# VectorE splits all seven table chunks, ScalarE builds two chunks of one-hots, and three buffer sets replace two

## The chip, the core and the metric

The kernel runs on one core of a Trainium2 chip. The core has TensorE (PE, matrix multiplications; its weight loads are listed as PEld), VectorE (DVE), ScalarE (ACT) and GpSimd (POOL), which run their own instruction streams and meet through semaphores, and a SyncE queue (SP) that issues DMAs. The metric is device time in microseconds (us), the median of several runs; lower is better.

## The reference

Embedding bags: 512 bags, 32 features, up to 20 ids per bag and feature, and a table of 12500 rows of 64 float32 for each feature. For each bag and feature the rows of the first `lengths` ids are added up.

```python
B, F, V, L, E = (512, 32, 12500, 20, 64)
flat = tables.reshape(F * V, E)
offs = jnp.arange(F)[None, :, None] * V
emb = flat[ids + offs]
mask = (jnp.arange(L) < lengths[..., None]).astype(emb.dtype)
pooled = jnp.einsum('bfle,bfl->bfe', emb, mask)
out = jnp.nan_to_num(pooled.reshape(B, F * E))
```

## The kernel before

The 32 features are divided. The first 19 (M) are **counted**: the whole table of a feature is loaded in order and multiplied by a matrix of counts. The other 13 are **gathered**: row by row with indirect DMAs of GpSimd.

**Counted features.** The table of a feature lies in SBUF as 128 partitions x 98 rows (J), in 7 chunks of 14 rows. A row id is p * 98 + j. For the counts, an id is written as a one-hot of p and a one-hot of j, and their product, summed over the lookups by TensorE, counts how often a bag asks for (p, j). A half of the bags (h = 0, 1) has 43 groups of 6 bags: 42 of them in 7 stages of 6 groups, and a single one ahead. So a feature has 14 stages, and a stage has 3 slots (pairs of groups). VectorE makes the one-hots: in `onehots` one instruction for p of a whole stage (L794, two operands in SBUF) and one for j of each group (L796, one operand in SBUF and two scalars a partition), 6 a stage; `single` does the group ahead (L780, L782). TensorE multiplies them in `count` (L569) into a pair of PSUM banks, ScalarE copies the pair into the counts (`save_counts`, L511), and TensorE in `multiply` (L578) multiplies counts by table rows, 28 matmuls a stage, into `sums`. There are 2 pair banks (SETS) and 2 sets of one-hots (AHEAD): VectorE starts a stage when the stage two before it has been counted. In `phase`, the products of one half run between the counts of the next; the second half of a feature needs a chunk's parts ready from its stage 7 + c on.

**Parts of the table.** float32 rows are multiplied as three bfloat16 parts. The high part is the upper 16 bits, copied by ScalarE (`save_high`, L524). For chunks 1, 3, 4 and 6 VectorE subtracts it from the table (`cut_rest`, L803: `remains`, two operands in SBUF), ScalarE rounds that to the middle part (`save_cut_middle`, L536), and VectorE subtracts once more for the low part (`cut_low`, L808, two operands in SBUF). For chunks 0, 2 and 5 the difference is made in PSUM instead: ScalarE copies the chunk into a bank pair `rest` (`copy_chunk`, L519), TensorE subtracts with a negated unit matrix (`take_away`, L597), ScalarE saves the middle part (`save_middle`, L528), TensorE subtracts again, and ScalarE saves the low part (`save_low`, L532). Which step is done in which slot or stage is written out by hand (PARTED_AT, HIGH_AT, MIDDLE_AT, PARTED_BY_VECTOR); each engine takes its steps in that order.

**Gathered features.** The 13 features x 512 bags are 52 tiles of 128 bags, sorted by length. GpSimd first scatters their records (52 indirect DMAs, L439), then gathers: in `gather` one indirect DMA for each row of a tile (L464, 537 in all), into 8 buffers. VectorE adds up a tile in `add_rows` (L850, L853, both with two operands in SBUF, and the reduction L856), one tile every 13/3 stages. The sums of four tiles are cleaned and then stored by `put` (L474, four indirect DMAs of GpSimd). `put` stands among the gathers of the next body of 8 tiles, and `add_rows` for the first of each four tiles waits until the four sums made eight tiles earlier are stored:

```python
if b and k % SLOTS == 0:
    dve.wait_ge(gathered_stored[k // SLOTS], 16 * SLOTS * b)
```

```python
for k in range(tiles):
    if not first and k % SLOTS == PUT_AT:
        put(b - 1, k // SLOTS)
    gather(b, k)
```

A gather also waits for a count of `counted`, so that it doesn't run far ahead of TensorE, and for its buffer to be filled with zeros by the SP queue, which reloads table chunks as well. After the last stage TensorE runs 196 products for the last half, VectorE reads the sums (`read_sums`, L827), cleans them (`clean_pooled`), and SP stores them.

Of the kernel before, what the change touches and what calls it, by code (L numbers as in the profile page):

```python
# [23 lines left out]
P = 128  # L24
# [3 lines left out]
SETS = 2  # L28
PARTS = 3
CHUNKS = 7  # L30
PER_CHUNK = 6
PAIRS = PER_CHUNK // 2
AHEAD = 2
# [59 lines left out]
def build_embedding_bag(nc, ids, lengths, tables, lookup_ids, lookup_lengths, lookup_place, ramps, triangle,  # L93
# [28 lines left out]
    assert STAGES % AHEAD == 0 and P_COLUMNS % 2 == 0 and L < 32 and LAST_BAGS == 4 and 2 * EVICTIONS % SETS == 0  # L122
# [14 lines left out]
    with ExitStack() as ctx:  # L137
# [15 lines left out]
        remains = sb("remains", [P, 2, CE], F32)  # L153
# [5 lines left out]
        worth = sb("worth", [P, 2], F16)  # L159
        back_a_slot = sb("back_a_slot", [P, 1], F32)  # L160
        lane = sb("lane", [P, 1], I32)
        minus_eye = sb("minus_eye", [P, P], BF16)
# [60 lines left out]
        rest = psum("rest", [P, 2, 512], F32)  # L223
# [15 lines left out]
        eye_ready = sem("eye_ready")  # L239
        rest_begun = sem("rest_begun")  # L240
        chunk_copied = sem("chunk_copied")
        rest_ready = sem("rest_ready")
        middle_ready = sem("middle_ready")
        low_ready = sem("low_ready")
        low_saved = sem("low_saved")
        parts_ready = sem("parts_ready")
        table_used = sem("table_used")
        onehots_ready = sem("onehots_ready")
        counted = sem("counted")
# [23 lines left out]

        def group(f, h, c, i):

            return f * (2 * GROUPS) + c * PER_CHUNK + (h * GROUPS + i + 1)
# [11 lines left out]

        by_vector = sorted(PARTED_BY_VECTOR.values())
        begun_in = {u: c for c, u in PARTED_AT.items()}  # L290
        high_in = {u: c for c, u in HIGH_AT.items()}
        middle_in = {u: c for c, u in MIDDLE_AT.items()}
        PARTED = len(PARTED_AT)

        def parted(f, c):

            return f * PARTED + sorted(PARTED_AT).index(c) + 1

        def whole(c):
            return table[:, c * CE:(c + 1) * CE]  # L300

        def both_halves(c):
            return whole(c).rearrange("p (x j e) -> p x j e", x=2, e=E)

        def rest_halves():
            return rest[:, :, 0:CE // 2].rearrange("p x (j e) -> p x j e", e=E)

        def part_halves(part, c):
            return parts[:, c * JC:(c + 1) * JC, part, :].rearrange("p (x j) e -> p x j e", x=2)
# [7 lines left out]
        def remains_of(c):  # L317
            return remains[:, by_vector.index(c) % 2, :].rearrange("p (j e) -> p j e", e=E)

        def upper_half(c, x):  # L320
            uppers = whole(c).bitcast(BF16).rearrange("p (n y) -> p n y", y=2)[:, :, 1]
            return uppers[:, x * CE // 2:(x + 1) * CE // 2]
# [4 lines left out]
        def onehot_set(h, c, i):  # L327

            return h % AHEAD if i < 0 else (h * CHUNKS + c) % AHEAD

# [165 lines left out]
        def _(act):  # L496
# [16 lines left out]
            def copy_chunk(f, c):  # L513
                if f == 0 and c == min(PARTED_AT):
                    act.wait_ge(rest_begun, 1)
                elif parted(f, c) > 1:
                    act.wait_ge(low_saved, parted(f, c) - 1)
                act.wait_ge(table_in[c], f * 16 + 16)
                nc.scalar.activation(rest_halves(), both_halves(c), ACT.Copy).then_inc(chunk_copied, 1)  # L519

# [5 lines left out]
            def save_middle(f, c):  # L526
                act.wait_ge(rest_ready, parted(f, c))
                nc.scalar.activation(part_halves(1, c), rest_halves(), ACT.Copy).then_inc(middle_ready, 1)  # L528

            def save_low(f, c):  # L530
                act.wait_ge(low_ready, parted(f, c))
                nc.scalar.activation(part_halves(2, c), rest_halves(), ACT.Copy).then_inc(low_saved, 1)  # L532

            def save_cut_middle(f, c):
                act.wait_ge(rest_done, f * len(by_vector) + by_vector.index(c) + 1)
                nc.scalar.activation(part_rows(1, c), remains_of(c), ACT.Copy).then_inc(cut_middle_saved, 1)  # L536

            for f in range(M):
                for h in range(2):
                    save_counts(f, h, 0, -1)  # L540
                    for c in range(CHUNKS):
                        for q in range(PAIRS):
                            save_counts(f, h, c, q)
                            u = slot(h, c, q)
                            if u - 2 in begun_in:
                                save_low(f, begun_in[u - 2])
                            if u - 1 in begun_in:
                                save_middle(f, begun_in[u - 1])
                            if u in begun_in:
                                copy_chunk(f, begun_in[u])  # L550
                            if u in high_in:
                                save_high(f, high_in[u])
                            if u in middle_in:
                                save_cut_middle(f, middle_in[u])

        @block.tensor
        def _(pe):
            def count(f, h, c, q):
# [5 lines left out]
                for x in range(1 if q < 0 else 2):  # L564
                    i = -1 if q < 0 else 2 * q + x
                    pe.wait_ge(onehots_ready, group(f, h, c, i) + 1)
# [18 lines left out]

            def begin_rest():

                pe.wait_ge(eye_ready, 1)
                pe.wait_ge(ramps_in, 32)
                for x in range(2):  # L590
                    last = nc.tensor.matmul(rest[:, x, :], minus_eye[:], ramp[:, 0:512], start=True, stop=True)
                last.then_inc(rest_begun, 1)

            def take_away(part, c, done):
                for x in range(2):
                    taken = part_halves(1, c)[:, x] if part else upper_half(c, x)
                    last = nc.tensor.matmul(rest[:, x, 0:CE // 2], minus_eye[:], taken,  # L597
                                            start=False, stop=True, skip_group_check=True)
                last.then_inc(done, 1)

            def part_table(f, u):

                if u - 2 in begun_in:
                    pe.wait_ge(middle_ready, parted(f, begun_in[u - 2]))
                    take_away(1, begun_in[u - 2], low_ready)
                if u - 1 in begun_in:
                    pe.wait_ge(chunk_copied, parted(f, begun_in[u - 1]))
                    take_away(0, begun_in[u - 1], rest_ready)

            def phase(f, h, with_counts=True, with_products=True):  # L610
# [10 lines left out]
                for c in range(CHUNKS):  # L621
                    for q in range(PAIRS):
                        if with_counts:
                            count(f, h, c, q)
                        if with_products:
                            if h == 1 and q == 0:

                                pe.wait_ge(high_saved, f * CHUNKS + (c + 1))
                                if c in PARTED_AT:
                                    pe.wait_ge(low_saved, parted(f, c))  # L630
                                else:
                                    pe.wait_ge(parts_ready, f * (CHUNKS - PARTED) + by_vector.index(c) + 1)
# [14 lines left out]
            begin_rest()  # L647
# [8 lines left out]
        def _(dve):  # L656
# [71 lines left out]
            def columns_of_lookups(halves):  # L728
# [12 lines left out]
                step(nc.vector.tensor_scalar(last, last, back_a_slot[:], None, ALU.add))  # L741

# [9 lines left out]

            def negate_eye():
                dve.wait_ge(ramps_in, 32)
                nc.vector.tensor_scalar(minus_eye[:], ramp_twice[:, :, 0], lane[:], -1.0, ALU.is_equal,
                                        ALU.mult).then_inc(eye_ready, 1)
# [28 lines left out]
            def onehots(f, h, c, i):  # L785
# [3 lines left out]
                if i == 0:  # L789
                    stage = f * STAGES + h * CHUNKS + c  # L790
                    if stage >= AHEAD:
                        dve.wait_ge(counted, eviction_at(stage - AHEAD, PAIRS - 1) + 1)
                    of_chunk = p_of[:, 2 * f + h, c * PER_CHUNK:(c + 1) * PER_CHUNK].rearrange("p (k x) -> p k x", x=2)
                    nc.vector.tensor_tensor(onehot_p[:, s, 1:, :, :], ramp_twice.unsqueeze(1).to_broadcast([P, PAIRS, P, 2]),  # L794
                                            of_chunk.unsqueeze(2).to_broadcast([P, PAIRS, P, 2]), ALU.is_equal)
# [3 lines left out]
            def cut_rest(f, c):  # L799

                dve.wait_ge(table_in[c], f * 16 + 16)
# [3 lines left out]
            def cut_low(f, c):  # L805

                dve.wait_ge(cut_middle_saved, f * len(by_vector) + by_vector.index(c) + 1)
# [58 lines left out]
            def chunk(f, h, c):  # L866
# [25 lines left out]
            negate_eye()  # L892
# [63 lines left out]
```

## Time and profile before

| | |
|---|---|
| median of 3 runs | 1047.38 us (1044.8 to 1050.84) |
| the profiled execution | 1040.89 us, span 1039.1 us |
| granted TensorE clock, mean | 0.969 |
| TensorE busy | 927.3 us (89%) |
| VectorE busy | 928.0 us (89%) |
| ScalarE busy | 818.9 us (79%) |
| GpSimd busy | 769.0 us (74%) |

The profile is of one execution. The span runs from the first to the last instruction; the execution's own time is 1.8 us longer. Busy time is the union of an engine's instructions; register work, waits and the issuing of DMAs are not in it. "idle before" is the time in which an engine stood still just ahead of a group's instructions, with what ended most of it; "issue" there means that nothing is seen that it waited for.

### The profile page before, as it was taken

How to read it: one execution, taken by the hardware profiler on the slowest of the kernel's cores; microseconds unless marked ns; L12 is line 12 of the kernel's file. 1: busy time of each engine (PE TensorE's matmuls, PEld its weight loads, DVE VectorE, ACT ScalarE, POOL GpSimd, SP SyncE). 2: the span in 40 equal slices, each digit the busy share in tenths (PEclk: the TensorE clock that was granted, in tenths of full speed). 3: DMA queues.
4: the chain of work that ended last, by engine and by line, in shares of the span. 5: the costliest groups of instructions: out<-in, count | busy, mean ns of one | idle time of the engine just before them, and what ended most of it. 6: DMA issues, size and time to landing. Idle time of an engine off the chain costs nothing.

```text
span 1039.1 us, 28119 instructions
## 1 busy us (share of the span) xinstructions
PE 927.3 (89%) x9315; PEld 796.1 (77%) x9315; DVE 928.0 (89%) x2524; ACT 818.9 (79%) x1217; POOL 769.0 (74%) x667
## 2 busy tenths in 40 slices
PE   2399999999999999999999989979999797998996
PEld 0188888888888887878788878867878685887875
DVE  9997979999999999999999989979999796998980
ACT  2588888979797979797979777959697777796870
POOL 2876777788887787887878787878787787887510
PEclk9689999999999999999999989999999899998998
DMA  5144142626253534444344534334353434151400
GB/s 220 41 177 117 46 138 58 196 54 195 88 160 111 156 108 152 129 120 136 116 142 133 152 94 149 101 116 134 115 163 105 145 87 136 26 145 27 127 25 6
DMA packets 67286, 120.72 MB, mean 116 GB/s; under 512 B 32329, under 2 KB 34131, under 8 KB 67208
## 3 DMA queue, kind: packets, MB, share of 16 engines
q1 hardware_dynamic: 45240, 99.89, 30.0%
q0 software_dynamic: 20768, 19.49, 8.5%
q10 hardware_dynamic: 1200, 0.62, 0.2%
q14 instruction: 70, 0.57, 0.2%
q8 instruction: 8, 0.13, 0.1%
HBM read 81.61 MB, written 4.75 MB: 83 GB/s over the span
## 4 chain that ended last, share of the span: by engine, by line
PE 43%; DVE 35%; POOL 7%; ACT 6%; issue 4%; DVEq 2%; DMA 1%; POOLq 1%
PE sums L578 30%; DVE onehot_j L796 13%; PE pairs L569 11%; POOL rows L464 5%; DVE onehot_p L794 4%; DVE remains L803 3%; DVE parts L808 3%; PE rest L597 2%; DVE rows L850 2%; ACT counts L511 2%; DVE gathered L856 2%; DVEq L845 2%; POOL out_gathered L474 1%; DVE rows L853 1%; ACT parts L524 1%
## 5 line engine op out<-in xcount | busy, mean ns | idle before, releaser
L464 POOL DMA_INDIRECT rows<-tables,row_now x537 | 641.5, 1195 | 166.9 <-issue 138.1
L578 PE MATMUL sums<-parts,counts 128*128 128x192 bf16 x7448 | 752.5, 248 | 0.0
L578 PEld LDWEIGHTS sums<-parts,counts 128*128 128x128 fp8e3 x7448 | 644.3, 99 | 44.8 <-issue 1.9
L511 ACT ACTIVATE counts<-pairs 128x588 int16<-128x588 f32 (+1 forms) x836 | 530.1, 653 | 153.3 <-PE pairs L569 143.2
L796 DVE TENSOR_SCALAR onehot_j<-ramp,j_of,worth 128x296 bf16<-128x296 f16 x1596 | 465.2, 351 | 0.0
L569 PE MATMUL pairs<-onehot_j,onehot_p 128*128 128x294 bf16 x1634 | 353.2, 296 | 87.1 <-DVE onehot_j L796 67.5
L569 PEld LDWEIGHTS pairs<-onehot_j,onehot_p 128*128 128x128 bf16 x1634 | 153.1, 99 | 152.0 <-DVE onehot_j L796 73.0
L794 DVE TENSOR_TENSOR onehot_p<-ramp,p_of 128x768 bf16<-128x768 f16 x266 | 145.4, 547 | 39.9 <-PE pairs L569 39.1
L524 ACT ACTIVATE parts<-table 128x896 int16<-128x896 int16 x133 | 125.8, 946 | 0.0
L536 ACT ACTIVATE parts<-remains 128x896 bf16<-128x896 f32 x76 | 72.8, 958 | 25.7 <-DVE remains L803 25.7
L474 POOL DMA_INDIRECT out_gathered<-gathered,place_now x52 | 62.2, 1197 | 38.0 <-DVE gathered L820 22.5
L808 DVE TENSOR_TENSOR parts<-remains,parts 128x896 bf16<-128x896 f32 x76 | 82.3, 1083 | 3.8 <-ACT parts L536 3.0
L439 POOL DMA_INDIRECT sorted_records<-records,rank x52 | 58.8, 1130 | 32.2 <-DVE records L672 16.6
L803 DVE TENSOR_TENSOR remains<-table 128x896 f32<-128x896 f32 x76 | 82.1, 1081 | 0.0
L850 DVE TENSOR_TENSOR rows<-rows 128x640 f32<-128x640 f32 x52 | 42.4, 816 | 32.1 <-issue 32.0
L528 ACT ACTIVATE parts<-rest 128x896 bf16<-128x896 f32 x57 | 52.3, 917 | 6.8 <-PE rest L597 2.9
L532 ACT ACTIVATE parts<-rest 128x896 bf16<-128x896 f32 x57 | 52.3, 917 | 5.3 <-PE rest L597 0.5
L519 ACT ACTIVATE rest<-table 128x896 f32<-128x896 f32 x57 | 53.5, 939 | 0.0
L856 DVE TENSOR_REDUCE gathered<-rows 128x64 f32<-128x320 f32 x52 | 36.9, 709 | 1.8
L827 DVE TENSOR_REDUCE pooled<-sums 128x128 f32<-128x384 f32 x38 | 20.7, 544 | 18.6 <-PE sums L578 18.6
L597 PE MATMUL rest<-parts,minus_eye 128*128 128x448 bf16 x114 | 32.2, 365 | 4.2 <-DVE onehot_j L796 0.5
L597 PE MATMUL rest<-table,minus_eye 128*128 128x448 bf16 x114 | 33.0, 371 | 2.3 <-ACT rest L519 1.6
(73 smaller groups left out, 160.5 us busy)
## 6 DMA issues: line engine op xcount, KB each, us to landing
table<-tables SPq DMA_DIRECT2D x133, 448.0 KB
rows<-zeros SPq DMA_DIRECT2D x52, 640.0 KB
rows<-tables,row_now POOLq DMA_INDIRECT x537, 3.4
out_counted<-pooled SPq DMA_DIRECT2D x114, 21.0 KB
sorted_records<-records,rank POOLq DMA_INDIRECT x52
out_gathered<-gathered,place_now POOLq DMA_INDIRECT x52
rows<-lookup_ids SPq DMA_DIRECT2D x1, 774.0 KB, 7.8
rows<-lookup_lengths SPq DMA_DIRECT2D x1, 774.0 KB, 9.3
```

The costliest lines, as they stand in the source:

```text
L464: nc.gpsimd.indirect_dma_start(out=rows[:, k, l * E:(l + 1) * E], out_offset=None, in_=table_rows, in_offset=bass.IndirectOffsetOnAxis(ap= ...
L474: nc.gpsimd.indirect_dma_start(out=out_gathered, out_offset=bass.IndirectOffsetOnAxis(ap=place_now[:, k:k + 1], axis=0), in_=gathered[:, k ...
L511: nc.scalar.activation(dst, src, ACT.Copy).then_inc(counts_saved, 1)
L524: nc.scalar.activation(part_rows(0, c).bitcast(I16), uppers, ACT.Copy).then_inc(high_saved, 1)
L536: nc.scalar.activation(part_rows(1, c), remains_of(c), ACT.Copy).then_inc(cut_middle_saved, 1)
L569: last = nc.tensor.matmul(pair(h, c, q)[:, x, 0:WIDE], onehot_p[:, s, k, :, side], onehot_j[:, s, i + 1, 0:WIDE], start=True, stop=True)
L578: last = nc.tensor.matmul(sums[h][:, k * PARTS * E:(k + 1) * PARTS * E], counts[h][:, j, :, k], parts[:, j].rearrange("p t e -> p (t e)"), ...
L597: last = nc.tensor.matmul(rest[:, x, 0:CE // 2], minus_eye[:], taken, start=False, stop=True, skip_group_check=True)
L794: nc.vector.tensor_tensor(onehot_p[:, s, 1:, :, :], ramp_twice.unsqueeze(1).to_broadcast([P, PAIRS, P, 2]), of_chunk.unsqueeze(2).to_broad ...
L796: nc.vector.tensor_scalar(onehot_j[:, s, i + 1, :], ramp[:, 2 * P:], j_of[:, n:n + 1], worth[:, 0:1], ALU.is_equal, ALU.mult).then_inc(one ...
L803: nc.vector.tensor_tensor(remains_of(c), table_rows_of(c), uppers, ALU.subtract).then_inc(rest_done, 1)
L808: nc.vector.tensor_tensor(part_rows(2, c), remains_of(c), part_rows(1, c), ALU.subtract).then_inc(parts_ready, 1)
```

## The change

All seven chunks take the way over VectorE: `cut_rest`, `save_cut_middle`, `cut_low`, with three buffers of `remains`. The way over `rest` in PSUM is gone (`copy_chunk`, `save_middle`, `save_low`, `take_away`, `begin_rest`). The PSUM banks of `rest` become a third pair (SETS = 3), and there are three sets of one-hots (AHEAD = 3). For one chunk of each half (chunk 3 of the first, 6 of the second) ScalarE makes the one-hots of j: it squares the difference of the ramp and j (six instructions) and takes one Relu of weight x (1 - square) over all six. VectorE then makes only the one-hot of p in these stages.

```diff
-SETS = 2
+SETS = 3
-AHEAD = 2
+AHEAD = 3
-PARTED_AT = {0: 9, 2: 16, 5: 28}
-HIGH_AT = {0: 7, 1: 12, 2: 19, 3: 22, 4: 24, 5: 25, 6: 34}
-PARTED_BY_VECTOR = {5: 1, 7: 3, 9: 4, 11: 6}
-MIDDLE_AT = {1: 14, 3: 20, 4: 26, 6: 32}
+CUT_AT = {4: 0, 5: 1, 6: 2, 8: 3, 9: 4, 10: 5, 11: 6}
+LOW_AT = {stage + 2: c for stage, c in CUT_AT.items()}
+HIGH_AT = {0: 9, 1: 12, 2: 16, 3: 19, 4: 22, 5: 25, 6: 28}
+MIDDLE_AT = {c: 3 * stage - 1 for stage, c in CUT_AT.items()}
+REMAINS = 3
+BY_SCALAR = 3, 6
+SQUARES_AT = {1: (0, 1), 3: (2, 3), 5: (4, 5)}, {33: (0, 1), 35: (2, 3), 36: (4, 5)}
+ONEHOTS_AT = 7, 37
...
-        remains = sb("remains", [P, 2, CE], F32)
+        remains = sb("remains", [P, REMAINS, CE], F32)
+        squares = sb("squares", [P, PER_CHUNK, ROOM], BF16)
-        rest = psum("rest", [P, 2, 512], F32)
...
+            def square(f, h, i):
+                made = nc.scalar.activation(squares[:, i, :], ramp[:, 2 * P:], ACT.Square, bias=minus_j[:, 2 * f + h, i:i + 1])
+                if i == PER_CHUNK - 1:
+                    made.then_inc(squared, 1)
+            def scalar_chunk(f, h):
+                s = onehot_set(h, BY_SCALAR[h], 0)
+                act.wait_ge(squared, f * 2 + (h + 1))
+                nc.scalar.activation(onehot_j[:, s, 1:, :], squares[:], ACT.Relu, bias=weights[:, 0:1],
+                                     scale=weights[:, 1:2]).then_inc(scalar_onehots, 1)
...
-                            if u - 2 in begun_in:
-                                save_low(f, begun_in[u - 2])
-                            if u - 1 in begun_in:
-                                save_middle(f, begun_in[u - 1])
-                            if u in begun_in:
-                                copy_chunk(f, begun_in[u])
+                            if u == ONEHOTS_AT[h]:
+                                scalar_chunk(f, h)
+                            for i in SQUARES_AT[h].get(u, ()):
+                                square(f, h, i)
...
-                        if with_counts:
-                            part_table(f, slot(h, c, q))
...
-                    if stage >= AHEAD:
-                        dve.wait_ge(counted, eviction_at(stage - AHEAD, PAIRS - 1) + 1)
+                    behind = AHEAD - 1 if stage % STAGES < 2 else AHEAD
+                    if stage >= behind:
+                        dve.wait_ge(counted, eviction_at(stage - behind, PAIRS - 1) + 1)
...
+                if c == BY_SCALAR[h]:
+                    return
...
-                    if stage in PARTED_BY_VECTOR and i == 1:
-                        cut_rest(f, PARTED_BY_VECTOR[stage])
-                    if stage - 1 in PARTED_BY_VECTOR and i == 4:
-                        cut_low(f, PARTED_BY_VECTOR[stage - 1])
+                    if stage in CUT_AT and i == 1:
+                        cut_rest(f, CUT_AT[stage])
+                    if stage in LOW_AT and i == 4:
+                        cut_low(f, LOW_AT[stage])
```

## Rows read from the trace of the kernel before

**Rows 1.** Busy time of the engines from the page: us, share, instructions.

```profile
PE 927.3 (89%) x9315; PEld 796.1 (77%) x9315; DVE 928.0 (89%) x2524; ACT 818.9 (79%) x1217; POOL 769.0 (74%) x667
```

**Rows 2.** Stretches: each engine's busy us (count), TensorE clock, DMA share, GB/s.

```profile
219.00:272.00 53.00, 50.40 (x523) 43.88 (x521) 50.68 (x138) 45.61 (x69) 42.73 (x34) 1.00 0.41 126
908.00:961.00 53.00, 47.36 (x467) 40.90 (x465) 46.17 (x125) 41.38 (x61) 42.33 (x36) 0.94 0.31 84
```

**Rows 3.** Groups of GpSimd from 104 to 946 us: busy, mean ns | idle before.

```profile
L464 POOL DMA_INDIRECT rows<-tables,row_now x517 | 620.4, 1200 | 160.8 <-issue 132.0 <-PE pairs L569 28.9
L474 POOL DMA_INDIRECT out_gathered<-gathered,place_now x44 | 52.5, 1192 | 13.4 <-issue 11.3 <-PE pairs L569 2.1
```

**Rows 4.** GpSimd's waits in the same stretch: us in total, times, longest.

```profile
POOL rows L464 <- issue: 132.0, 433, 0.3
POOL rows L464 <- PE pairs L569: 28.9, 84, 3.6
```

**Rows 5.** Timeline of GpSimd, its first record [idle before <- releaser].

```profile
19.28 1.18 POOL L439 DMA_INDIRECT sorted_records<-records,rank  x1 [16.62 <-DVE records L672]
```

**Rows 6.** Chain that ended last, two stretches: start us, us, what.

```profile
806.42 2.56 DMA out_gathered<-gathered,place_now
810.32 0.89 DVE rows L850
...
945.82 2.13 DMA out_gathered<-gathered,place_now
949.29 0.83 DVE rows L850
```

**Rows 7.** VectorE's waits from 104 to 1012 us.

```profile
DVE rows L850 <- issue: 32.0, 10, 8.8
DVE onehot_p L794 <- PE pairs L569: 31.5, 44, 1.4
```

**Rows 8.** Single lines: count, duration ns min/median/max, first and last start.

```profile
L464 POOL DMA_INDIRECT rows<-tables,row_now x537: 993/1032/2047, 103.2 to 973.0; - x179
L808 DVE TENSOR_TENSOR parts<-remains,parts x76: 1071/1082/1095, 50.3 to 1006.4; 128x896 bf16<-128x896 f32 x76
```

**Rows 9.** Timeline of GpSimd and VectorE near 510 us: start, us.

```profile
508.25 1.00 POOL L464 DMA_INDIRECT rows<-tables,row_now  x1 [0.30 <-issue]
512.53 2.03 POOL L464 DMA_INDIRECT rows<-tables,row_now  x1 [0.30 <-issue]
...
512.61 1.08 DVE L808 TENSOR_TENSOR parts<-remains,parts 128x896 bf16<-128x896 f32 x1
```

**Rows 10.** Groups over the whole span: count | busy, mean ns | idle before.

```profile
L464 POOL DMA_INDIRECT rows<-tables,row_now x537 | 641.5, 1195 | 166.9 <-issue 138.1 <-PE pairs L569 28.9
L794 DVE TENSOR_TENSOR onehot_p<-ramp,p_of 128x768 bf16<-128x768 f16 x266 | 145.4, 547 | 39.9 <-PE pairs L569 39.1
L808 DVE TENSOR_TENSOR parts<-remains,parts 128x896 bf16<-128x896 f32 x76 | 82.3, 1083 | 3.8 <-ACT parts L536 3.0 <-issue 0.4
L850 DVE TENSOR_TENSOR rows<-rows 128x640 f32<-128x640 f32 x52 | 42.4, 816 | 32.1 <-issue 32.0
L853 DVE TENSOR_TENSOR rows<-rows 128x320 f32<-128x320 f32 x52 | 25.6, 492 | 1.8
```

**Rows 11.** Chain near 510 us, where pieces run from start to start.

```profile
508.81 1.00 DVE remains L803
509.81 1.07 DVE onehot_j L796 x4
```

**Rows 12.** Groups of ScalarE, forms apart, and one of TensorE.

```profile
L511 ACT ACTIVATE counts<-pairs 128x588 int16<-128x588 f32 x798 | 519.6, 667 | 137.8 <-PE pairs L569 127.6 <-issue 4.4
L536 ACT ACTIVATE parts<-remains 128x896 bf16<-128x896 f32 x76 | 72.8, 958 | 25.7 <-DVE remains L803 25.7
L511 ACT ACT_TABLE_LOAD x1 | 1.3, 1283 | 2.3 <-issue 2.3
...
L597 PE MATMUL rest<-table,minus_eye 128*128 128x448 bf16 x114 | 33.0, 371 | 2.3 <-ACT rest L519 1.6
```

More of the change, by code:

```diff
@@ L121, in build_embedding_bag @@
     assert J % CHUNKS == 0 and GROUPS * GROUP >= HALF and PER_CHUNK % 2 == 0 and CHUNKS * PER_CHUNK == LAST
-    assert STAGES % AHEAD == 0 and P_COLUMNS % 2 == 0 and L < 32 and LAST_BAGS == 4 and 2 * EVICTIONS % SETS == 0
+    assert P_COLUMNS % 2 == 0 and L < 32 and LAST_BAGS == 4 and PAIRS == 3 and sorted(CUT_AT.values()) == list(range(CHUNKS))
     assert L % 4 == 0 and TRIO * L <= 64 and WIDE <= 512 and HALF == 2 * P and 2 * PARTS * E <= 512
@@ L272, in build_embedding_bag @@
         gathered_stored = [sem(f"gathered_stored{x}") for x in range(2)]
+        IN_HALF = 1 + (CHUNKS - 1) * PER_CHUNK + 1
         def group(f, h, c, i):
-            return f * (2 * GROUPS) + c * PER_CHUNK + (h * GROUPS + i + 1)
+            made = 0 if i < 0 else 1 + sum(1 if x == BY_SCALAR[h] else PER_CHUNK for x in range(c))
+            return f * (2 * IN_HALF) + (h * IN_HALF + made + max(i, 0))
         def eviction(f, h, c, q):
@@ L317, in remains_of @@
         def remains_of(c):
[L318 to L322, printed above, removed]
+            return remains[:, c % REMAINS, :].rearrange("p (j e) -> p j e", e=E)
         def lookup_group(c, i):
@@ L327, in onehot_set @@
         def onehot_set(h, c, i):
-            return h % AHEAD if i < 0 else (h * CHUNKS + c) % AHEAD
+            if i < 0:
+                return h
+            stage = h * CHUNKS + c
+            return stage % AHEAD if stage < STAGES - 2 else stage - (STAGES - 2)
         def buffer_p(i):
@@ L511, in save_counts @@
                 nc.scalar.activation(dst, src, ACT.Copy).then_inc(counts_saved, 1)
[L513 to L519, printed above, removed]
             def save_high(f, c):
@@ L565, in count @@
                     i = -1 if q < 0 else 2 * q + x
-                    pe.wait_ge(onehots_ready, group(f, h, c, i) + 1)
+                    if i < 0 or c != BY_SCALAR[h]:
+                        pe.wait_ge(onehots_ready, group(f, h, c, i) + 1)
+                    elif i == 0:
+                        pe.wait_ge(onehots_ready, group(f, h, c, i) + 1)
+                        pe.wait_ge(scalar_onehots, f * 2 + (h + 1))
+                        pe.sem_inc(count_begun, 1)
                     s = onehot_set(h, c, i)
@@ L584, in multiply @@
                     last.then_inc(table_used, 1)
[L586 to L608, printed above, removed]
             def phase(f, h, with_counts=True, with_products=True):
@@ L741, in columns_of_lookups @@
                 step(nc.vector.tensor_scalar(last, last, back_a_slot[:], None, ALU.add))
+                for h in range(2):
+                    c = BY_SCALAR[h]
+                    these = slice(halves.start + h, halves.stop, 2)
+                    of_half = j_of[:].rearrange("p (h g) -> p h g", g=GROUPS)[:, these, c * PER_CHUNK:(c + 1) * PER_CHUNK]
+                    nc.vector.tensor_scalar(minus_j[:, these, :], of_half, -1.0, None, ALU.mult).then_inc(minus_ready, 1)
             def weigh_lookups():
@@ L799, in cut_rest @@
             def cut_rest(f, c):
+                held = f * CHUNKS + c - REMAINS if c >= REMAINS else (f - 1) * CHUNKS + max(range(c, CHUNKS, REMAINS))
+                if held >= 0:
+                    dve.wait_ge(parts_ready, held + 1)
                 dve.wait_ge(table_in[c], f * 16 + 16)
@@ L891, in _ @@
             count_lengths()
-            negate_eye()
+            dve.wait_ge(ramps_in, 32)
             dve.wait_ge(first_lookups_in, 32)
```

56 lines of the change are left out of this document (18 added, 38 removed).

## The prediction

> **What bounds the kernel now.** I read the busy times of the page first. VectorE and TensorE are busy for 89% of the span and GpSimd for 74% [rows 1]. By that GpSimd looks like an engine with room. The table of stretches says something else. GpSimd is busy for 42.3 to 42.7 us of every 53, whether VectorE is busy for 50.7 or for 46.2 in the same stretch [rows 2]. An engine whose load stays constant while the others rise and fall sets the pace, or has a clock of its own.
>
> The groups of GpSimd's instructions settle which. From 104 to 946 us its 561 indirect DMAs are busy for 620.4 + 52.5 = 672.9 us, and the idle time ahead of them is 160.8 + 13.4 = 174.2 us, together 847 us, the whole stretch [rows 3]. The list of its waits shows that the idle time is not waiting. The releaser "issue" accounts for 0.3 us a time, and what is put down to TensorE's counts is 84 pieces with one long one of 3.6 us, so the other 83 are 0.3 us each as well [rows 4]. That is the gap that GpSimd takes between two indirect DMAs anyway. GpSimd works from the first record it scatters, at 19.28 us [rows 5], and then never stops: it scatters 52 tiles of records, then gathers table rows in 537 DMAs, with the 52 DMAs of `put` between them.
>
> The chain that ended last shows how this reaches the other engines. `add_rows` for the first tile of each four waits until the four results before it are stored, and `put` issues these stores only when GpSimd comes to it among its gathers. At 806.4 us the last store of a group is on its way, it lands at 809.0, and VectorE goes on at 810.3 [rows 6]. VectorE loses 32.0 us ahead of `add_rows`, in 10 waits of up to 8.8 us [rows 7]. The last of these waits ends at 949.3 us, after the store of 945.8 us [rows 6]. What follows takes 1040.9 - 949.3 = 91.6 us and holds no further long wait for GpSimd. So the time is GpSimd's time up to that point and a tail of some 92 us.
>
> **What slows GpSimd.** A gather takes 993 ns at best and 2047 at worst [rows 8]. The timeline shows why. A gather that starts at 512.53 us takes 2.03 us, and VectorE's L808, a subtraction with two operands in SBUF, runs from 512.61 to 513.69. The gather then ends 0.87 us after L808. A gather at 508.25 us has run for half a microsecond when L803 begins at 508.81 [rows 11], and takes 1.00 [rows 9]. So near its start a gather needs something that a VectorE instruction with two SBUF operands holds until its end. L794, L803, L808, L850 and L853 are of that kind, L796 is not.
>
> I test this as a rule. An undisturbed gather and its gap last 0.99 + 0.31 = 1.30 us. A two-operand instruction of length D, placed at random, meets a start with a chance of D / 1.30 and holds it D / 2 on average, so it costs GpSimd D x D / 2.6. With the lengths and counts of [rows 10], and L803 taken like L808: 152 table subtractions of 1.08 us give 68 us, 266 of 0.547 give 31, 52 of 0.816 give 13, 52 of 0.492 give 5, together 117 us. The gathers are 537 of the 641 indirect DMAs, so their share is 98 us. Their mean of 1195 ns [rows 10] is 202 over the best, or 108 us in all. The rule accounts for nine tenths of the delay.
>
> The Trainium skill, page "SBUF — State Buffer", section "SBUF: two separate sides", says that VectorE and GpSimd share a port pair under an exclusive lock: a VectorE instruction with two SBUF inputs (against a GpSimd one that reads SBUF) or the GpSimd one, whichever starts first, keeps it for the whole instruction. Here the trace shows only the first half of that: L808 never takes over 1095 ns in 76 times, against 1071 at best [rows 8], so GpSimd is not seen to hold VectorE up. By the second half VectorE would lose time too, which is a rival below.
>
> **The change, part by part.** A feature has 14 stages of six one-hots.
>
> *Table subtractions.* Three more chunks a feature go to `cut_rest` and `cut_low`: six more two-operand subtractions, each 1.00 us of VectorE from start to start [rows 11], +6.0 us. *One-hots to ScalarE.* Twelve L796 less, at 0.27 us [rows 11], -3.2 us. VectorE: +2.8 us a feature. That is not the largest effect. What counts is that the subtractions hold GpSimd, and that the removed one-hots never did.
>
> *GpSimd's price.* By the stores ahead of the last wait, 17 features (102 more subtractions) and eleven stages of the next one have gone by; there the new order has 12 where the old has 7, so 107 more. The price of one lies between nothing (if fourteen held GpSimd no longer than eight did, the first rival) and the 1.03 us that the gather at 512.53 lost. The rule above gives 1.08 x 1.08 / 2.6 = 0.45, and scaled to what the gathers really lost (108 / 98) 0.49. I take 0.45, since in four stages two subtractions now stand only 0.8 us apart, and a gather held by the first often starts during the second and is held for part of it only. 107 x 0.45 = 48 us, with 0.32 to 0.58 giving 34 to 62.
>
> *Does VectorE hide it?* Without GpSimd, VectorE would have come to the last wait earlier than 949 by its 32 us, and by up to 31.5 us more that it waited for one-hot sets to come free [rows 7], which a third set may save. The change adds 17.8 x 2.8 = 50 us. So it comes there between 949 - 63 + 50 = 936 and 949 - 32 + 50 = 967, and GpSimd's store at 949 + 48 = 997. VectorE is early by 30 us or more, and waits. Hence the third sets, and all that TensorE saves, bring nothing before that point.
>
> *TensorE* loses L597, 228 matmuls in two groups like the 33.0 us one [rows 12]: 65 us, and two waits for ScalarE with each chunk. It is not the bound, so nothing comes of it before the tail. The freed PSUM becomes the third pair bank.
>
> *ScalarE* loses three passes for each of three chunks (L519, L528, L532, like L536 of 0.96 us): -8.6 us a feature. It gains three L536 (+2.9), 12 squares of 296 elements and 2 Relus of 1776. No row has these. A square lies between nothing and the 0.67 us of a 588-element copy, in proportion 0.34; a Relu is near two L536, 1.9 us [rows 12]. That is 4.1 + 3.8 us, in all +2.2 on 41 to 46 of 53 us [rows 2]. GpSimd's stretch of 847 us [rows 3] holds some 16 features, 53 us each, and 55 after the change. ScalarE is hidden under that, at half as much again for the new ones too.
> By the Trainium skill, page "ScalarE: Activation LUTs", section "What ACT_TABLE_LOAD costs", an activation with a bias taken from memory takes about 280 ns and 0.833 ns an element, an estimate of 0.53 us for a square. The sum by it would be +4.4 us on ScalarE and the same time for the kernel.
>
> *New waits.* ScalarE's `scalar_chunk` starts two slots before TensorE wants its one-hots, and the copies of pair banks queue behind its 1.9 us; TensorE then waits, at most 1 us a half by these prices. VectorE's 30 us of room, nearly 2 us a feature, cover that. The start-up gets two small VectorE instructions more, under 0.5 us.
>
> *The tail* has 7 more subtractions (+7.0) and 18 one-hots less (-4.8), +2.2 us, against waits for one-hot sets of about 3 us that the third set may take away. I put it at 0, between -3 and +3. The 196 last products are unchanged.
>
> The sum: 1040.9 + 48 + 0 = 1089 us on the profiled execution, 4.6% more. The median of the three runs shown is 1047.4, 0.6% above the profiled execution, and the same factor on it gives 1096.
>
> **The rivals.**
> *Phase (faster).* The eight subtractions of before cost 8 x 0.49 = 3.9 us a feature. If the new order meets the starts of gathers less often, at under 3.9 / 14 = 0.28 us a subtraction, GpSimd ends earlier than before. At 0.20 it saves 1.1 us a feature, 20 us in all, so 1021 us, or 1027 on the median, if VectorE comes at its earliest. For it: one-hots fix the order, so phases can lock. Against it: a two-operand instruction of 1.08 us covers 83% of GpSimd's period of 1.30 wherever it falls. Chance 0.07.
> *The gathers don't mind.* The delay is something that comes with L808 but not with its number. GpSimd's end stays, VectorE arrives at 936 to 967, and the time is 1041 to 1059, on the median 1047 to 1065. Against it: the rule that accounts for 98 of 108 us. Chance 0.07, a little over half of it within 0.5% of before.
> *VectorE's chain decides.* VectorE waits for GpSimd in each added subtraction: with 0.4 us on 107 of them it arrives at up to 967 + 43 = 1010, 13 behind GpSimd's 997, and the time is 1102, on the median 1108; with ScalarE's one-hots late by another 1 us a feature, 1125. Against it: L808's steady duration [rows 8]. Chance 0.05. The sentence on the port pair above (the skill's "SBUF — State Buffer") is the case for it.
> *Table loads.* The trace has one table load, 1.28 us [rows 12]. If Square and Relu need another table than Copy, eight visits a feature switch twice, +20 us a feature, and the time is over 1280. Chance 0.02.
> The forecast has 0.79, by itself 1078 to 1114.
>
> **How the numbers follow.** 1096 is the forecast's value. Within 0.5% is what a measurement of this kernel can't tell from no change. Faster holds the phase rival, 0.07; the same holds 0.04 of the second rival; slower is the rest, 0.89. The range of 1062 to 1116 leaves out the ends of the forecast's own range, the fast rival, most of the second and the table loads: two in ten.
>
> **What would show it.** In the profile after, the gathers' mean should be near 1.27 us in place of 1.20, with the shortest still 0.99 and gaps of 0.3; GpSimd still without a pause from 104 us on; VectorE's waits ahead of `add_rows` longer in sum (60 us or so), the last ending near 997; table subtractions of 1.08 us; one table load. The prediction is wrong if the gathers' mean stays at 1.20, or if it rises and the waits ahead of `add_rows` don't.

## The result, and the profile after

The changed kernel takes 1091.58 us (median of 10 runs, 1087.31 to 1093.02), the kernel before 1046.8 in the same sessions. The ratio is 1.0425, with a 95% interval of 1.0402 to 1.0448: slower, as forecast, and 4.4 us under the forecast of 1096. The profiled execution took 1091.46 us, where the sum had said 1089. The total hides steps that missed, and the profile shows them.

First the busy times of the page, to be held against [rows 1].

```profile
PE 883.1 (81%) x9085; PEld 788.4 (72%) x9085; DVE 978.9 (90%) x2415; ACT 872.6 (80%) x1369; POOL 816.0 (75%) x667
```

TensorE has 44 us less to do, VectorE 51 more, ScalarE 54 more. GpSimd has the same 667 instructions as before and is busy for 47 us more. Its groups and its waits from 112 to 987 us answer to [rows 3] and [rows 4] (columns as there).

```profile
L451 POOL DMA_INDIRECT rows<-tables,row_now x516 | 655.4, 1270 | 157.3 <-issue 128.3 <-PE pairs L556 29.0
L461 POOL DMA_INDIRECT out_gathered<-gathered,place_now x43 | 49.3, 1147 | 13.1 <-issue 9.8 <-PE pairs L556 3.4
...
POOL rows L451 <- issue: 128.3, 421, 0.3
POOL rows L451 <- PE pairs L556: 29.0, 95, 0.3
```

Busy and idle time fill the 875 us again, and no wait is longer than the gap of 0.3 us. The mean gather went from 1200 to 1270 ns; 1.27 was forecast. The best one is still 992 ns (first line below, against [rows 8]), so gathers are not slower in themselves, they are held more often. The subtractions are not held in turn: the first of a chunk takes 1141 ns at most (second line).

```profile
L451 POOL DMA_INDIRECT rows<-tables,row_now x537: 992/1179/2112, 110.8 to 1018.1; - x179
...
L771 DVE TENSOR_TENSOR remains<-table x133: 1072/1081/1141, 28.0 to 1047.5; 128x896 f32<-128x896 f32 x133
```

The next lines are GpSimd's last `put` ahead of the tile of [rows 6], and then twice `add_rows` at the first tile of a four (in brackets VectorE's idle time ahead of it).

```profile
987.19 1.23 POOL L461 DMA_INDIRECT out_gathered<-gathered,place_now  x1 [0.30 <-issue]
...
850.68 0.83 DVE L818 TENSOR_TENSOR rows<-rows 128x640 f32<-128x640 f32 x1 [9.49 <-issue]
...
995.03 0.81 DVE L818 TENSOR_TENSOR rows<-rows 128x640 f32<-128x640 f32 x1
```

The store is issued at 987.2 in place of 945.8: GpSimd is 41.4 us later. At 850.7 VectorE has waited 9.5 us for GpSimd, as forecast. But at 995.0 it does not: there it is VectorE that comes late, by 4.4 us. From that point the rest takes 1091.46 - 995.03 = 96.4 us in place of 91.6, another 4.8. So the 50.6 us (1091.46 - 1040.89) between the two profiled executions are 41.4 of GpSimd, 4.4 of VectorE behind GpSimd, and 4.8 in the tail.

The tail is longer because VectorE waits longer for TensorE's last sums (before, then after):

```profile
DVE pooled L827 <- PE sums L578: 18.6, 2, 15.8
```

```profile
DVE pooled L795 <- PE sums L565: 23.8, 2, 15.8
```

The waits say why VectorE was not early. They are totals in us, counts, and the longest.

```profile
DVE onehot_p L754 <- PE pairs L556: 37.3, 26, 2.6
PE pairs L556 <- ACT onehot_j L517: 36.9, 37, 2.3
...
DVE rows L818 <- issue: 27.9, 9, 9.5
```

VectorE waits 27.9 us ahead of `add_rows`, fewer than the 32.0 of [rows 7], where 60 were forecast. It still waits 37.3 us for one-hot sets, in spite of the third set. And TensorE has a wait that was not there: it stands for 36.9 us in 37 pieces until ScalarE has its one-hots.

A second new wait of TensorE is the larger one. It stands ahead of its products, `multiply` (before, then after; the last numbers are the idle time ahead of them):

```profile
L578 PE MATMUL sums<-parts,counts 128*128 128x192 bf16 x7448 | 752.5, 248 | 0.0
```

```profile
L565 PE MATMUL sums<-parts,counts 128*128 128x192 bf16 x7448 | 764.3, 250 | 68.6 <-issue 44.3
```

The trace has 39 such waits, about two a feature, and each of them ends less than 0.2 us after the end of a `cut_low`, those put down to "issue" too. The diff gives a reason, though no run tests it: LOW_AT has the low parts of chunks 3 to 6 made in stages 10 to 13, the very stages (7 + c) whose products need them. The order before made them one or two stages ahead. The longest in the tail:

```profile
1050.47 1.44 PE L565 MATMUL sums<-parts,counts 128*128 128x192 bf16 x8 [2.56 <-DVE parts L776]
```

ScalarE's new forms, from the page, are a square and a Relu:

```profile
L510 ACT ACTIVATE squares<-ramp,minus_j 128x296 bf16<-128x296 f16 x228 | 109.6, 531 | 0.0
L517 ACT ACTIVATE onehot_j<-squares,weights 128x1776 bf16<-128x1776 bf16 x38 | 70.7, 1860 | 0.0
```

### The profile page after: what moved, and what is told of

Its sections match the earlier page's. It is cut to its first block, busy times and chain, and to the rows that moved or that the text cites. A ratio compares the mean times of both kernels' runs of the same rounds, so it can differ in the third digit from the quotient of the medians.

```text
span 1089.7 us, 27520 instructions
## 1 busy us (share of the span) xinstructions
PE 883.1 (81%) x9085; PEld 788.4 (72%) x9085; DVE 978.9 (90%) x2415; ACT 872.6 (80%) x1369; POOL 816.0 (75%) x667
## 4 chain that ended last, share of the span: by engine, by line
DVE 41%; PE 29%; ACT 17%; issue 7%; DMA 3%; DVEq 2%; POOL 1%; POOLq 0%
PE sums L565 21%; DVE onehot_j L761 15%; PE pairs L556 8%; ACT counts L498 7%; DVE remains L771 6%; DVE parts L776 5%; DVE onehot_p L754 4%; ACT onehot_j L517 4%; ACT squares L510 3%; DVE rows L818 2%; DMA table<-tables 2%; DVEq L813 2%; DVE rows L821 1%; ACT parts L503 1%; DVE gathered L824 1%
## 5 line engine op out<-in xcount | busy, mean ns | idle before, releaser
L565 PE MATMUL sums<-parts,counts 128*128 128x192 bf16 x7448 | 764.3, 250 | 68.6 <-issue 44.3
L451 POOL DMA_INDIRECT rows<-tables,row_now x537 | 681.3, 1269 | 167.1 <-issue 133.8
L761 DVE TENSOR_SCALAR onehot_j<-ramp,j_of,worth 128x296 bf16<-128x296 f16 x1368 | 414.6, 356 | 0.0
L507 ACT ACTIVATE parts<-remains 128x896 bf16<-128x896 f32 x133 | 127.9, 962 | 64.1 <-DVE remains L771 64.0
L754 DVE TENSOR_TENSOR onehot_p<-ramp,p_of 128x768 bf16<-128x768 f16 x266 | 144.2, 544 | 38.2 <-PE pairs L556 37.3
L771 DVE TENSOR_TENSOR remains<-table 128x896 f32<-128x896 f32 x133 | 144.0, 1083 | 4.2 <-DMA table<-tables 3.9
L776 DVE TENSOR_TENSOR parts<-remains,parts 128x896 bf16<-128x896 f32 x133 | 138.6, 1042 | 0.0
L510 ACT ACTIVATE squares<-ramp,minus_j 128x296 bf16<-128x296 f16 x228 | 109.6, 531 | 0.0
L517 ACT ACTIVATE onehot_j<-squares,weights 128x1776 bf16<-128x1776 bf16 x38 | 70.7, 1860 | 0.0
L818 DVE TENSOR_TENSOR rows<-rows 128x640 f32<-128x640 f32 x52 | 42.4, 815 | 27.9 <-issue 27.9
L824 DVE TENSOR_REDUCE gathered<-rows 128x64 f32<-128x320 f32 x52 | 36.9, 710 | 1.8
L821 DVE TENSOR_TENSOR rows<-rows 128x320 f32<-128x320 f32 x52 | 25.6, 492 | 1.8
L741 DVE TENSOR_SCALAR onehot_j<-ramp,j_of,worth 128x296 bf16<-128x296 f16 x38 | 15.7, 414 | 0.0
L739 DVE TENSOR_SCALAR onehot_p<-ramp,p_of 128x128 bf16<-128x128 f16 x38 | 11.1, 292 | 0.0
```

Of the source, the lines that this page charges most:

```text
L451: nc.gpsimd.indirect_dma_start(out=rows[:, k, l * E:(l + 1) * E], out_offset=None, in_=table_rows, in_offset=bass.IndirectOffsetOnAxis(ap= ...
L510: made = nc.scalar.activation(squares[:, i, :], ramp[:, 2 * P:], ACT.Square, bias=minus_j[:, 2 * f + h, i:i + 1])
L517: nc.scalar.activation(onehot_j[:, s, 1:, :], squares[:], ACT.Relu, bias=weights[:, 0:1], scale=weights[:, 1:2]).then_inc(scalar_onehots, 1)
L565: last = nc.tensor.matmul(sums[h][:, k * PARTS * E:(k + 1) * PARTS * E], counts[h][:, j, :, k], parts[:, j].rearrange("p t e -> p (t e)"), ...
L754: made = nc.vector.tensor_tensor(onehot_p[:, s, 1:, :, :], ramp_twice.unsqueeze(1).to_broadcast([P, PAIRS, P, 2]), of_chunk.unsqueeze(2).t ...
L761: nc.vector.tensor_scalar(onehot_j[:, s, i + 1, :], ramp[:, 2 * P:], j_of[:, n:n + 1], worth[:, 0:1], ALU.is_equal, ALU.mult).then_inc(one ...
```

## The experiments

**Without GpSimd's bound, before and after.** Both kernels gather at most four rows a bag, so that GpSimd is busy for a third of the time; the rows past the fourth are left out.

```diff
-depth_f, depth_f, 2.0, None, ALU.max
+depth_f, depth_f, 2.0, 4.0, ALU.max, ALU.min
-turn_f[:, 1, :], turn_f[:, 1, :], 1.0, None, ALU.max
+turn_f[:, 1, :], turn_f[:, 1, :], 1.0, 2.0, ALU.max, ALU.min
```

The kernel before: 

> The kernel before, with at most four rows gathered for each bag of the last 13 features; the rows past the fourth are left out of the sums. GpSimd is then no bound. Theory (GpSimd's end sets the time before and after): VectorE loses its 32 us of waits ahead of add_rows and the time falls by 25 to 35 us, to about 1015. Rival (VectorE's own chain sets the time): it falls by less than 10 us.

Measured: 1008.2 us, 0.9648 of before (0.961 to 0.9686). GpSimd's lateness cost the kernel before 38 us, a little more than the 25 to 35 expected.

The changed kernel: 

> The changed kernel, with at most four rows gathered for each bag; the rows past the fourth are left out of the sums. Theory: GpSimd's end sets most of the time after the change, so without it the time falls by 30 us or more, to 1040 to 1060. Rival (VectorE's added subtractions and the waits for ScalarE's one-hots are what made it slower): it stays above 1080, and most of the 45 us between the two kernels is still there against the kernel before with short gathers.

Measured: 1062.9 us, 29 below the changed kernel. The waits ahead of `add_rows` are gone but for 3.5 us, those for one-hot sets are not:

```profile
DVE onehot_p L754 <- PE pairs L556: 39.5, 26, 2.9
```

Neither expectation holds by itself. GpSimd is worth 29 us after the change, so it decides much of the time. But without it the two kernels lie 54.7 us apart: VectorE's chain alone became longer by more than the kernel did. Two chains grew by 41 and 55 us, and the later one sets each stretch.

**The same VectorE time in two kinds of instructions.** Added to the kernel before, three times a feature, into a spare tile:

```diff
+spare = sb("spare", [P, CE], F32)
...
+if stage in (1, 3, 13) and i == 1:
+    nc.vector.tensor_tensor(spare[:], zeros[:, 0:CE], zeros[:, L * E - CE:], ALU.subtract)
```

> The kernel before with three more subtractions of 128x896 elements with two SBUF operands a feature, into a spare tile that nothing reads. VectorE has 3 us a feature more to do, about what the change adds. Theory (each such instruction holds GpSimd 0.39 to 0.45 us): 54 of them by the last store make GpSimd 21 to 24 us later, the gathers' mean rises from 1.20 to about 1.23, and the time is 1065 to 1075. Rival (VectorE's work counts): the same time as with the same work in one-operand instructions.

```diff
+if stage in (1, 3, 13) and i == 1:
+    n = (2 * f + h) * GROUPS + lookup_group(c, i)
+    for k in range(4):
+        nc.vector.tensor_scalar(spare[:].bitcast(BF16)[:, k * ROOM:(k + 1) * ROOM], ramp[:, 2 * P:], j_of[:, n:n + 1],
+                                worth[:, 0:1], ALU.is_equal, ALU.mult)
```

> The kernel before with twelve more one-hots a feature (one SBUF operand), into a spare tile that nothing reads, four in each of the three places of the run with the subtractions: 3.2 us of VectorE a feature. Theory: the gathers' mean stays at 1.19 to 1.20, VectorE's added work goes into its waits for GpSimd, and the time is 1047 to 1055. Rival (VectorE's work counts): as slow as with the three subtractions, 1065 or more.

Measured: 1079.5 us with two operands (ratio 1.0328, 1.0287 to 1.0369), 1048.2 with one (1.0029, 1.0004 to 1.0053). GpSimd's gathers, first with two operands, then with one:

```profile
L465 POOL DMA_INDIRECT rows<-tables,row_now x537 | 680.1, 1266 | 166.5 <-issue 137.1 <-PE pairs L570 29.4
```

```profile
L465 POOL DMA_INDIRECT rows<-tables,row_now x537 | 647.1, 1205 | 167.6 <-issue 138.7 <-PE pairs L570 29.0
```

This is the clearest pair: nearly the same VectorE time (busy 977.5 and 983.0 us), and 31 us apart, with the gathers' mean. With one operand, VectorE's added time goes mostly into its waits: those for one-hot sets fall from 39.1 to 8.3 us, those ahead of `add_rows` from 32.0 to 20.2.

The added one-hots are also shorter, 0.27 us each, so the pair alone doesn't part the kind of the operands from the length. The traces do. In all fourteen together, 41 gathers were 0.12 us old while the reduction of `add_rows` (one operand in SBUF, 0.71 us) had 0.2 us or more still to run, and none took over 1002 ns. Of 782 that met a first subtraction or a half of one in the same way, 777 took over 1060 ns. The kind of the operands counts, as the theory says.

The size was off: 32.9 us where 21 to 24 were expected. The trace shows where the rest comes from (the table below): the added subtractions themselves held gathers for 25 us, 0.43 each as the rule has it, and the kernel's own two-operand instructions held them for 14 us more than before.

**Halved subtractions.** Each subtraction in two halves of seven rows, with a one-hot between:

```diff
-if stage in PARTED_BY_VECTOR and i == 1:
-    cut_rest(f, PARTED_BY_VECTOR[stage])
+if stage in PARTED_BY_VECTOR and i in (1, 2):
+    cut_rest(f, PARTED_BY_VECTOR[stage], i - 1)
-if stage - 1 in PARTED_BY_VECTOR and i == 4:
-    cut_low(f, PARTED_BY_VECTOR[stage - 1])
+if stage - 1 in PARTED_BY_VECTOR and i in (4, 5):
+    cut_low(f, PARTED_BY_VECTOR[stage - 1], i - 4)
...
+these = slice(x * JC // 2, (x + 1) * JC // 2)
```

> The kernel before with each two-operand table subtraction in two halves of 128x448 elements and a one-hot between them. Theory (a two-operand instruction of length D costs GpSimd D x D / 2.6): a half of about 0.58 us costs 0.13, two of them 0.26 in place of 0.45, so 152 subtractions cost GpSimd some 29 us less; VectorE has 0.07 us more for each, 10 us in all. The gathers' mean falls to about 1.15 and the time to 1022 to 1033. Rival (GpSimd is held for as long as two-operand work lasts, however it is cut): the gathers' mean stays at 1.20 and the time is 1047 or more.

Measured: 1026.4 us, 0.9813 of before (0.9786 to 0.9839), gathers 1160 ns on average. Below both kernels, by 1.9% of the kernel before, where the rule put it. The same edit in the changed kernel:

> The changed kernel with each of its table subtractions in two halves with a one-hot between them (in the stages where ScalarE makes the one-hots the halves follow each other). Theory: GpSimd's end comes 0.19 us earlier for each, some 45 us, so that VectorE's chain decides, which took 1063 with short gathers and has 266 x 0.07 = 19 us more: 1075 to 1085. Rival (GpSimd is held for as long as two-operand work lasts): 1092 or more.

Measured: 1099.6 us, 8 more than the changed kernel, and the gathers' mean rose to 1285 ns. As a forecast of the time the rule fails here. The timeline of one stage shows how a half can still cost much (GpSimd, then VectorE):

```profile
703.02 1.57 POOL L451 DMA_INDIRECT rows<-tables,row_now  x1 [0.30 <-issue]
704.89 1.57 POOL L451 DMA_INDIRECT rows<-tables,row_now  x1 [0.30 <-issue]
...
703.10 0.62 DVE L773 TENSOR_TENSOR remains<-table 128x448 f32<-128x448 f32 x1
...
704.97 0.62 DVE L783 TENSOR_TENSOR parts<-remains,parts 128x448 bf16<-128x448 f32 x1
```

Both gathers start 0.08 us ahead of a half and are held for all of it. A held gather ends 0.87 us after its holder and the next one starts 0.30 later; in this order of work that is where the next half but one begins. Of the 178 gathers that halves held in this run, 126 were held for 0.53 us or more, nearly a whole half. Starts are not spread evenly, as the rule takes them to be.

**Place.** So I moved `cut_low` in the kernel before, with nothing else changed:

```diff
-if stage - 1 in PARTED_BY_VECTOR and i == 4:
+if stage - 1 in PARTED_BY_VECTOR and i == 1:
```

> The kernel before with one change: the second subtraction of a chunk (cut_low) stands after the second one-hot of its stage in place of the fifth. The same instructions with the same lengths. Theory of the place (a gather that the one-hots of p held starts again 1.2 to 1.3 us after their end, which is where cut_low begins when five one-hots of j stand between; after two it is half over): the second subtraction's gathers lose some 0.3 us less each, 20 to 30 us in all, the gathers' mean falls to about 1.15, and the time is 1018 to 1030. Rival (only the length of a two-operand instruction counts, its place does not): the gathers' mean stays at 1.19 to 1.20 and the time within 0.5% of 1047.

Measured: 1038.0 us, 0.9923 (0.9898 to 0.9947), gathers 1183 ns. Neither expectation holds: place does something, but 12 ns a gather are far from the 45 expected, and VectorE now waits 22.0 us for the middle parts.

**Who holds the gathers.** Nearly every held gather ends 0.82 to 0.91 us after a VectorE instruction, the one that held it, so the traces can be read gather by gather. The table adds up, in us over the whole run, what gathers took beyond the 0.993 us of an undisturbed one, by the instruction that held them.

| kernel | subtractions | one-hots of p | additions of `add_rows` | all |
|---|---|---|---|---|
| before | 70 (152 of them) | 18 | 16 | 108 |
| changed | 118 (266) | 15 | 12 | 148 |
| before, more two-operand work | 78 (152), 25 added (57) | 22 | 18 | 147 |
| before, more one-operand work | 73 (152) | 22 | 14 | 114 |
| before, halved | 51 (304 halves) | 18 | 12 | 90 |
| changed, halved | 97 (532 halves) | 26 | 22 | 157 |
| before, `cut_low` earlier | 58 (152) | 23 | 16 | 102 |

Each experiment did to its own instructions what its theory said, at least in kind. Halves hold for less than wholes in both kernels. The earlier `cut_low` alone held 45 us before and 26 now, as the theory of the place expected; where 35 gathers were held for 0.95 us or more by one, none is now. But a gather that one instruction lets pass, or delays, meets another. In the changed kernel with halves the one-hots of p and `add_rows` hold some 20 us more, all that the halves save, and in 9 gathers the hold of a half went on through the scaling of `pooled` right behind it, 7 us in all. So gathers lose 8 us more than in the changed kernel, and the kernel is 8 us slower. Which instruction holds a gather is shown; why these take over was not tested by a run.

**The third sets undone** in the changed kernel:

```diff
-SETS = 3
+SETS = 2
-AHEAD = 3
+AHEAD = 2
-return stage % AHEAD if stage < STAGES - 2 else stage - (STAGES - 2)
+return stage % AHEAD
-behind = AHEAD - 1 if stage % STAGES < 2 else AHEAD
+behind = AHEAD
```

> The changed kernel with two sets of one-hots and two pair banks again. Theory (GpSimd's end and VectorE's work decide, the third sets bring nothing): within 1% of the changed kernel, 1085 to 1102. Rival (the third sets are a gain that the rest hides): 1105 or more.

Measured: 1130.4 us (1.0813). The rival holds. VectorE's waits for one-hot sets are the reason, and it hardly waits for GpSimd (6.8 us ahead of `add_rows`):

```profile
DVE onehot_p L754 <- PE pairs L556: 93.4, 78, 2.6
```

**ScalarE's one-hots undone** in the changed kernel:

```diff
-BY_SCALAR = 3, 6
+BY_SCALAR = -1, -1
-if u == ONEHOTS_AT[h]:
-    scalar_chunk(f, h)
-for i in SQUARES_AT[h].get(u, ()):
-    square(f, h, i)
...
```

> The changed kernel with all one-hots of j by VectorE again, nothing of them by ScalarE: 12 x 0.27 = 3.2 us a feature more for VectorE, 60 us in all. Theory: VectorE's chain without GpSimd took 1063, so it comes to 1110 to 1123 and decides. Rival (TensorE's waits for ScalarE's one-hots, 37 us in the profile, are what holds VectorE's chain up): 1092 or less.

Measured: 1095.3 us (1.0476, 1.0443 to 1.0509), under the 1110 of the theory and above the 1092 of the rival, 4 us from the changed kernel. VectorE is busy for 1037.4 us, 58 more, and its waits for one-hot sets fall from 37.3 to 3.6 us, those ahead of `add_rows` from 27.9 to 13.9. Most of the work that ScalarE took from VectorE had come back as waiting.

**ScalarE's one-hots earlier,** with and without GpSimd's bound:

```diff
-SQUARES_AT = {1: (0, 1), 3: (2, 3), 5: (4, 5)}, {33: (0, 1), 35: (2, 3), 36: (4, 5)}
+SQUARES_AT = {0: (0, 1), 1: (2, 3), 2: (4, 5)}, {30: (0, 1), 31: (2, 3), 33: (4, 5)}
-ONEHOTS_AT = 7, 37
+ONEHOTS_AT = 4, 35
```

> The changed kernel with ScalarE's squares and Relu moved two or three slots ahead, so that its one-hots are there four or five slots before TensorE wants them. Theory (TensorE's waits for ScalarE's one-hots, 37 us in the profile, hold up VectorE's chain, and GpSimd's end, some 5 us behind it, then decides): TensorE's waits for them fall below 5 us, GpSimd's waits ahead of add_rows grow, and the time is 1080 to 1088. Rival (VectorE's chain is as long as its work): within 0.5% of the changed kernel's 1092.

Measured: 1088.4 us (1.0401, 1.0372 to 1.0431), 3 us below the changed kernel, a difference that two such intervals don't part; the time fits the rival's range too. But the profile is as the theory has it: TensorE's waits for ScalarE's one-hots are gone from the list, and VectorE waits more for GpSimd and less for sets.

```profile
DVE rows L818 <- issue: 47.7, 15, 11.4
...
DVE onehot_p L754 <- PE pairs L556: 20.8, 17, 2.9
```

> The same, with at most four rows gathered for each bag (the rows past the fourth are left out of the sums), so that GpSimd doesn't decide. Theory: VectorE's chain is shorter by most of the waits of TensorE for ScalarE's one-hots, 1030 to 1045 in place of 1063. Rival (VectorE's chain is as long as its work): 1055 or more.

Measured: 1038.0 us in place of 1062.9. So the late one-hots made VectorE's chain 25 us longer, and under GpSimd's bound nearly all of that is hidden: with the chain 25 us shorter the kernel gains 3 at most, and GpSimd is now worth 1088.4 - 1038.0 = 50 us. TensorE's waits for low parts are still there (65 us). No run of the changed kernel makes the low parts earlier, so what they cost stays open.

**A faster version.** The kernel before, halved subtractions, and a third set of one-hots alone:

> The kernel before with halved subtractions (1026 us) and a third set of one-hots, two pair banks as before. Theory (VectorE's 33 us of waits for one-hot sets are time that a third set gives back, until GpSimd's end decides): 1005 to 1020, with the waits for sets below 15 us. Rival (VectorE's waits for sets only move elsewhere, TensorE decides): within 0.5% of 1026.

Measured: 1018.1 us, 0.9739 of before (0.9712 to 0.9766). Waits for sets fall from 32.6 us (with halves alone) to 4.3; instead VectorE waits 33.3 us for the middle parts. It beats both kernels.

## Why the prediction was right, and where it was wrong

*GpSimd's price* was right in kind. The list of GpSimd's waits with nothing above 0.3 us, the unchanged best gather, and the pair of two- and one-operand instructions show it. The term was mis-sized: 41.4 us by the last store where 48 were forecast. The table says why. The 114 added subtractions hold gathers for 47 us more over the whole run, 0.42 each, near the 0.45 of the rule. But one-hots of p and `add_rows` hold them for 7 us less, a change that the sum put at nothing. The price of an added instruction is no constant; what the others then hold belongs to it, and they can hold less, as here, or more, as in the pair.

*"VectorE is early by 30 us or more, and waits"* failed. By the prediction's own sign of being wrong (the gathers' mean rises and the waits ahead of `add_rows` don't) its account is wrong here, though its number is close: they fell from 32.0 to 27.9 us. I had subtracted up to 31.5 us that a third set might save. Measured without GpSimd's bound, VectorE's chain grew by 55 us; its busy time accounts for 50 of that, as the sum had it, and the waits for sets stayed where they were (36.3 and 39.5 us). The cause lies in *New waits*: 1.0 us a half for ScalarE's one-hots (36.9 / 37) was sized rightly and its effect was not. TensorE's lateness comes back to VectorE as waiting for sets. With early one-hots these waits are 15.6 us, and the chain is 25 us shorter. The same list left out TensorE's wait for low parts, 68.6 us, which the new order of `cut_low` brings.

*"The third sets ... bring nothing before that point"* failed for the same reason. In the changed kernel the two third sets together are worth 39 us, since without them VectorE's chain passes GpSimd's end by far.

*The tail* was put at 0, between -3 and +3, and took 4.8 us more. The new waits reach it: TensorE stands 2.56 us for a low part until 1050.5 and 1.36 us for ScalarE's one-hots until 1059.9. Between them its clock is lower (0.57 granted from 1047 to 1055 us, mostly the level of 1.2 GHz, after 3.5 us of idling for VectorE's one-hots and then those 2.56). VectorE waits 5.2 us more for the sums.

*ScalarE's load* was not the matter, as said, but the lateness of its one-hots was. A square takes 531 ns, not the 0.34 us taken in proportion; the estimate of 0.53 from the Trainium skill, page "ScalarE: Activation LUTs", section "What ACT_TABLE_LOAD costs", was within 1% of that. A Relu takes 1.86 us, where two L536 gave 1.9.

*The rivals.* Phase is real: moving `cut_low` took 19 us off what it held, and others took up most of that. In the change itself it gave little: a subtraction holds 0.44 us on average in place of 0.46. "The gathers don't mind" is refuted by the pair. "VectorE's chain decides" named a hold on VectorE that is not there (no subtraction over 1141 ns), but its outcome was nearer than its chance of 0.05: VectorE came 4.4 us behind GpSimd, for the waits above, and with two sets it does decide. The table loads are out: the trace has one, as before. That the misses nearly cancel (GpSimd 7 us earlier, VectorE and tail 9 later) is why the sum came out so close. That is luck and no merit of the sum.

## What to carry to other kernels

An engine that is 75% busy can be the bound: look at its waits, and count the gap between its instructions as work. When VectorE takes over work, ask not only how long the instructions are but whether they read two operands from SBUF, as these hold up GpSimd's indirect DMAs; halving them, or keeping to one operand, can be worth more than the time they take. Try it each time: halving took 20 us off the kernel before and added 8 to the changed one, where other instructions caught the gathers. When steps move between engines, check that each is still made ahead of the stage that needs it. And two chains of nearly equal length hide each other: measure each with the other taken away before saying what a part of a change is worth.

## What was not expected of the hardware

The second subtraction took 1022 ns (median) in the changed kernel against 1082 before, with the same shapes; no run here shows why. GpSimd's indirect DMA, once held, ends 0.87 us after its holder, so a VectorE instruction of 0.62 us can cost a gather nearly its whole length, 126 times in one run, if the order of the work brings the two together. That VectorE is held in turn is not seen: of 133 subtractions none took over 1141 ns. The Trainium skill, page "SBUF — State Buffer", section "SBUF: two separate sides", lets whichever starts first keep the port pair for its whole instruction; for gathers of this kind the runs bear out the side of VectorE alone.
